# Cross-attention chain on one core: maxima scores two units ahead, PSUM places fixed by use

### What is the reference?

```python
def attention(q_in, k_in, heads):          # in each of the four layers
    q, k, v = q_in @ Wq + bq, k_in @ Wk + bk, k_in @ Wv + bv
    scores = einsum('bhqd,bhkd->bhqk', q, k) * scale + mask
    return einsum('bhqk,bhkd->bhqd', softmax(scores), v) @ Wo + bo

x = L0(x, ctx)    # 16 heads of 16, layer norm, then an MLP 256 -> 1024 -> 256 with gelu
x = L1(x, ctx)    # 32 heads of 8 on 8 key heads, a full additive float mask, layer norm
x = L2(ctx, x)    # x are the queries; keys are ctx and x (256), masked keys; rms norm and an MLP
x = L3(x, ctx)    # 16 heads of 16, gated residual, 128 keys
```

### Which lines change?

The scores for the maxima, the maxima and what follows them on ScalarE and GpSimd move one unit earlier: while unit n's scores less maxima are made, TensorE turns the maxima of unit n + 1 and makes the scores for the maxima of unit n + 2 (before: n and n + 1). In TensorE's program the first side steps of a unit go to its head, and the turned outputs of unit n - 2 stand before the turned maxima; VectorE's and ScalarE's programs are moved accordingly. `ps_d` is no longer taken in turn: its first bank holds the turned outputs and, beside them, the turned maxima of three units on; its second bank holds the weighted values. The division of unit n - 2 waits until the turned maxima of unit n + 1 have been copied out of its bank. The mask of a masked step is prepared three places earlier at the latest.

```diff
-        found[at].append(key)
+        found[min(at, places - 4) if key[0] == "MK" else at].append(key)
...
-        def att_bank(key):
-            return ps_d[att_use_of[key] % 2]
+        outputs_place, maxima_place = ps_d[0][:, 0:256], ps_d[0][:, 256:320].bitcast(BF16)
+        values_place = ps_d[1][:, 0:256]
...
 def turn_maxima(n):
     pe.wait_ge(m_ready.sem, m_ready.at(n))
-    d = att_take(("MT", n))
+    if n >= 1 and not is_masked(n - 1):
+        pe.wait_ge(mt_out.sem, mt_out.at(n - 1))
+    if n >= 4:
+        pe.wait_ge(ot_out.sem, ot_out.at(n - 4))
...
 def weighted_values(n):
-    d = att_take(("PV", n))
+    if n >= 1:
+        pe.wait_ge(pv_out.sem, pv_out.at(n - 1))
+    d = values_place
...
 def turn_outputs(n):
     pe.wait_ge(pv_out.sem, pv_out.at(n))
-    d = att_take(("OT", n))
+    if n >= 1:
+        pe.wait_ge(ot_out.sem, ot_out.at(n - 1))
+    if n + 2 < N and not is_masked(n + 2):
+        pe.wait_ge(mt_out.sem, mt_out.at(n + 2))
+    d = outputs_place
...
 # TensorE
+turn_maxima(0)
+for f in range(2):
+    scores_for_maxima(1, f)
 for n in range(N + 2):
-    if n < N and not is_masked(n):
-        turn_maxima(n)
-    if n + 1 < N:
+    for key in beside[n, 0] if n < N else ():
+        side_step(key)
+    if n >= 2:
+        turn_outputs(n - 2)
+    if n + 1 < N and not is_masked(n + 1):
+        turn_maxima(n + 1)
+    if n + 2 < N:
         for f in range(2):
-            scores_for_maxima(n + 1, f)
+            scores_for_maxima(n + 2, f)
     if n < N:
-        for key in beside[n, 0]:
-            side_step(key)
         if is_masked(n):
             turn_scores(n)
         else:
             scores_less_maxima(n)
-    if n >= 2:
-        turn_outputs(n - 2)
     if 1 <= n <= N:
         weighted_values(n - 1)
...
 # ScalarE
+def keep_maxima(n):
+    act.wait_ge(mt_full.sem, mt_full.at(n))
+    nc.scalar.activation(m_rows[:, n % 2, :], maxima_place, ACT.Copy).then_inc(*mt_out.rise(n))
...
-    if n < N and not is_masked(n):
-        (the same copy, of unit n, ahead of beside[n, 0])
     if n < N:
         for key in beside[n, 0]:
             side_step(key)
+        if n + 1 < N and not is_masked(n + 1):
+            keep_maxima(n + 1)
...
-    if is_masked(n + 1):
-        maxima_less_scores(n + 1)
     if n < N:
         for key in beside[n, 1]:
             side_step(key)
+    if is_masked(n + 2):
+        maxima_less_scores(n + 2)
...
 # VectorE
 def divide(n):
-    dve.wait_ge(ot_full.sem, ot_full.at(n))
+    if n + 3 < N and not is_masked(n + 3):
+        dve.wait_ge(mt_out.sem, mt_out.at(n + 3))
+    else:
+        dve.wait_ge(ot_full.sem, ot_full.at(n))
...
 for n in range(N + 2):
-    if n + 1 < N:
-        maxima(n + 1)
-    for h in range(2):
-        if h == 1 and n >= 2:
-            divide(n - 2)
-        for key in beside[n, h] if n < N else ():
-            side_step(key)
+    for key in beside[n, 0] if n < N else ():
+        side_step(key)
+    if n + 2 < N:
+        maxima(n + 2)
+    if n >= 2:
+        divide(n - 2)
+    for key in beside[n, 1] if n < N else ():
+        side_step(key)
...
 # GpSimd
-        if h == 0 and is_masked(n + 1):
-            scores_less_maxima(n + 1)
+        if h == 1 and is_masked(n + 2):
+            scores_less_maxima(n + 2)
```

More of the change, by code:

```diff
@@ L298, in is_masked @@
             return 0 <= n < N and layer_of(units[n][0]).float_mask
[L300 to L305, removed]
         halves = [(n, f) for n in range(N) for f in range(2)]
@@ L839, in side_step @@
                             last.then_inc(*s_full.rise(key))
-                def att_take(key):
-                    n = att_use_of[key]
-                    if n >= 2:
[L844 to L847, removed]
                 def scores_for_maxima(n, f):
@@ L871, in turn_maxima @@
                     pe.wait_ge(m_ready.sem, m_ready.at(n))
-                    d = att_take(("MT", n))
-                    nc.tensor.transpose(d[:, 0:64].bitcast(BF16), m_parts[:, n % 2, :], ident_b[:]).then_inc(
+                    if n >= 1 and not is_masked(n - 1):
+                        pe.wait_ge(mt_out.sem, mt_out.at(n - 1))
+                    if n >= 4:
+                        pe.wait_ge(ot_out.sem, ot_out.at(n - 4))
+                    nc.tensor.transpose(maxima_place, m_parts[:, n % 2, :], ident_b[:]).then_inc(
                         *mt_full.rise(n))
@@ L1126, in _ @@
                 act.wait_ge(*last_low(LAYERS[0], ("o",)))
+                keep_maxima(0)
                 for n in range(N + 1):
@@ L1131, in _ @@
                         load_columns(LAYERS[2])
-                    if n < N and not is_masked(n):
-                        act.wait_ge(mt_full.sem, mt_full.at(n))
-                        nc.scalar.activation(m_rows[:, n % 2, :], att_bank(("MT", n))[:, 0:64].bitcast(BF16),
-                                             ACT.Copy).then_inc(*mt_out.rise(n))
                     if n < N:
@@ L1151, in _ @@
                         width = layer_of(units[n - 1][0]).unit * 32
-                        nc.scalar.activation(o_t[:, (n - 1) % 2, 0:width], att_bank(("PV", n - 1))[:, 0:width],
+                        nc.scalar.activation(o_t[:, (n - 1) % 2, 0:width], values_place[:, 0:width],
                                              ACT.Copy).then_inc(*pv_out.rise(n - 1))
-                    if is_masked(n + 1):
-                        maxima_less_scores(n + 1)
                     if n < N:
@@ L1360, in maxima @@
                     for f in range(2):
+                        if is_masked(n - 2):
+                            dve.wait_ge(z_less[f].sem, z_less[f].at(n - 2))
                         dve.wait_ge(a_full.sem, a_full.at((n, f)))
@@ L1379, in divide @@
                         dve.wait_ge(bias_stored.sem, bias_stored.at("ok"))
-                    dve.wait_ge(ot_full.sem, ot_full.at(n))
-                    d = att_bank(("OT", n))[:, 0:U * 32].rearrange("p (h e) -> p h e", e=32)
+                    if n + 3 < N and not is_masked(n + 3):
+                        dve.wait_ge(mt_out.sem, mt_out.at(n + 3))
+                    else:
+                        dve.wait_ge(ot_full.sem, ot_full.at(n))
+                    d = outputs_place[:, 0:U * 32].rearrange("p (h e) -> p h e", e=32)
                     nc.vector.reciprocal(r_inv[:, n % 2, 0:U].unsqueeze(2), d[:, :, HD:HD + 1]).then_inc(*tick())
@@ L1439, in _ @@
                 maxima(0)
+                maxima(1)
                 for n in range(N + 2):
```

### What does the profiler show before the change?

How to read it: one execution, slowest core, us unless ns; L and a number is a source line. 1 busy time by engine, 2 the same in 40 slices (tenths; PEclk the granted TensorE clock), 3 DMA queues, 4 the chain that set the end, 5 groups by cost and what they waited for, 6 DMA issues and landing times.

```text
span 1276.7 us, 29206 instructions
## 1 busy us (share of the span) xinstructions
PE 978.4 (77%) x10976; PEld 852.4 (67%) x10976; DVE 763.3 (60%) x2903; ACT 612.4 (48%) x1483; POOL 481.2 (38%) x435
## 2 busy tenths in 40 slices
PE   2365777777888876767576785888888888889987
PEld 1255677766777765656565674777777777778765
DVE  3655565555457664756556564566666666557764
ACT  2043543454446765656455343545544544454543
POOL 2134343444344644544443232323323342442320
PEclk9577899999999997989888888999999999999998
DMA  3488145234442353345416534552552542347771
GB/s 103 109 186 191 39 108 125 81 95 106 78 93 51 67 116 60 77 91 109 95 45 147 137 87 109 118 113 78 133 124 77 109 100 66 77 108 158 175 158 43
DMA packets 117546, 132.21 MB, mean 104 GB/s; under 512 B 15760, under 2 KB 103840, under 8 KB 111648
## 3 DMA queue, kind: packets, MB, share of 16 engines
q1 hardware_dynamic: 81424, 97.90, 33.8%
q10 hardware_dynamic: 35984, 32.44, 11.2%
HBM read 91.76 MB, written 38.54 MB: 102 GB/s over the span
## 4 chain that ended last, share of the span: by engine, by line
PE 52%; DVE 15%; ACT 11%; DMA 9%; issue 6%; POOL 4%; ACTq 2%; SPq 1%; DVEq 0%; POOLq 0%
PE ps_s L715 28%; DMA c_lo<-ct 6%; PE ps_d L916 6%; PE ps_b L887 4%; PE ps_b L898 3%; PE ps_b L889 3%; PE ps_s L729 3%; PE ps_a L864 3%; DVE m_neg L1362 3%; ACT parts L1031 2%; PE ps_d L926 2%; ACT t L1047 2%; ACT t L978 2%; DVE t L1264 2%; ACT L1052 1%
## 5 line engine op out<-in xcount | busy, mean ns | idle before, releaser
L1141 ACT ACTIVATE probs<-ps_b 128x512 f32<-128x512 f32 x384 | 211.9, 595 | 202.2 <-PE ps_b L889 130.7
L1362 DVE TENSOR_REDUCE m_neg<-ps_a 128x4 f32<-128x512 f32 (+1 forms) x256 | 164.2, 683 | 42.6 <-PE ps_a L864 42.6
L887 PE MATMUL ps_b<-stacks 97*128 97x128 bf16 x1024 | 143.2, 229 | 43.6 <-ACT m_rows L1134 43.3
L1495 POOL TENSOR_TENSOR parts<-t,parts 128x512 bf16<-128x512 f32 x72 | 82.7, 1149 | 230.9 <-DVE parts L1274 230.9
L889 PE MATMUL ps_b<-m_rows,select 128*128 128x128 bf16 x1024 | 142.5, 229 | 0.0
L887 PEld LDWEIGHTS ps_b<-stacks 97*128 97x128 bf16 x1024 | 102.6, 103 | 58.3 <-ACT m_rows L1134 54.8
L864 PE MATMUL ps_a<-stacks 97*128 97x128 bf16 (+1 forms) x1280 | 122.9, 235 | 16.8 <-DVE m_neg L1352 13.0
L916 PE MATMUL ps_d<-probs,values 128*32 128x128 f32 x3072 | 130.5, 290 | 0.0
L1264 DVE SCALAR_TENSOR_TENSOR t<-ps_s,cols_L,parts 128x256 f32<-128x256 f32 (+1 forms) x104 | 45.8, 479 | 107.4 <-ACT parts L1031 107.4
L864 PEld LDWEIGHTS ps_a<-stacks 97*128 97x128 bf16 x1280 | 85.7, 100 | 30.9 <-DVE m_neg L1352 16.7
L889 PEld LDWEIGHTS ps_b<-m_rows,select 128*128 128x128 bf16 x1024 | 105.5, 103 | 0.2
(11 more groups left out here) (180 smaller groups left out, 2929.2 us busy)
## 6 DMA issues: line engine op xcount, KB each, us to landing
q_parts<-parts SPq DMA_DIRECT2D x32, 384.0 KB, 2.8
k_parts<-parts SPq DMA_DIRECT2D x32, 384.0 KB, 2.7
stacks<-q_parts SPq DMA_DIRECT2D x32, 384.0 KB
stacks<-k_parts SPq DMA_DIRECT2D x96, 128.0 KB
stacks<-k_parts SPq DMA_DIRECT2D x32, 384.0 KB
stacks<-q_parts SPq DMA_DIRECT2D x32, 256.0 KB
x_in<-x_after ACTq DMA_DIRECT2D x24, 256.0 KB, 8.2
x_tok<-x_after ACTq DMA_DIRECT2D x24, 256.0 KB, 6.1
```

Of the source, the lines that this page charges most:

```text
L887: nc.tensor.matmul(to, k_stack(i)[0:ROWS, k, (h0 + u) // layer.group, cut], q_stack(i)[0:ROWS, h0 + u, cut], start=True, stop=False)
L1141: nc.scalar.activation(probs[:, (2 * n + f) % 4, :], ps_b[f][:], ACT.Exp, scale=-1.0 if is_masked(n) and f else 1.0).then_inc(*b_out.rise( ...
L1362: nc.vector.tensor_reduce(out=m_neg[:, p, f * (U // 2):(f + 1) * (U // 2)], in_=ps_a[f][:].rearrange("p (h k) -> p h k", h=U // 2), axis=A ...
L1495: nc.gpsimd.tensor_tensor(out=parts[n % 2][0:rows_n, 2, 0:tiles, :], in0=temp(key)[0:rows_n, 0:tiles, :], in1=parts[n % 2][0:rows_n, 1, 0: ...
```

### How long did it take before?

| | |
|---|---|
| median of 3 runs | 1293.12 us (1274.16 to 1294.04) |
| profiled execution, its own time | 1278.46 us |
| its span | 1276.7 us |
| granted TensorE clock, mean | 0.914 |
| TensorE busy | 978.4 us (77%) |
| VectorE busy | 763.3 us (60%) |
| ScalarE busy | 612.4 us (48%) |
| GpSimd busy | 481.2 us (38%) |

### Faster or slower?

Change in run time: +2.7%.

The changed kernel takes 1317.3 us, the median of 4 runs (1307.16 to 1321.47), against 1283.98 us of the kernel before beside it: 1.0274 times, 95% interval 1.0144 to 1.0404. The kernel is slower, but this interval leaves open by how much; a second set of runs further down gives 1.025 times (1.0205 to 1.0296). The profiled execution has a span of 1305.3 us (before: 1276.7) at a mean granted clock of 0.905; it was the shortest of the four, 10 us under the median.

A forecast was written before the change was run, and what follows sets the result against it. The prediction took TensorE to set the pace where the change acts. From 1293.1 us it subtracted 45 us of waits and added 5 us for the masked layer: 1253, rounded to 1252 us, 8 times in 10 between 1220 and 1290.

The forecast's parts named there:

- nearly all of the 75.5 us of waits: TensorE's waits for the turned maxima and their copy, 43.3, 28.1 and 4.1 us, were to go nearly all from these places.
- 60% of it, 45 us: Share of the 75.5 us of TensorE waits taken as gained; the rest was to reappear partly as other waits.
- the masked layer costs 5 us net: In the 64 masked units, turned scores, maxima and division in series, at least 2.5 us each unit, were to cost 5 us net.
- the stacks, wanted a unit earlier: At the group boundaries, two waits of 3.8 us for the stacks might turn into some 25 us.
- The other side as a whole: Strongest way to a slower kernel: masked units 64 us longer and stacks some 25 us, against 75 us gained, about 1307 us.
- a stretch of 1 us in each masked unit: In the masked layer, the series of turned scores, maxima and division might lengthen each unit by 1 us, 64 us in all.

### Why was the prediction wrong?

The prediction was 1252 us, faster by 3%; measured were 1317.3 us, 1.0274 times the kernel before (1.0144 to 1.0404). The sum started from 1293.1 us, the median of three runs; four runs beside the changed kernel gave 1283.98.

**The main cause of the slower time is the new order of the programs, in the masked layer, L1, and in L2; the two units of lead add to it in L1, where they tie VectorE to TensorE's present unit.** In the profile L1 grew from 341.6 to 367.8 us (375.9 in a second profile of the changed kernel) and L2 from 373.1 to 395.4. With the masked units put back to one unit ahead and to the old order, the kernel takes 1.0014 times the kernel before (0.9979 to 1.005), and L1 343.7 us. With the lead alone put back, in the new order, L1 still takes 363.0 us: 19.3 us are the order's, 5 to 13 the lead's. By the medians of the whole kernel the two are nearer to each other: 17 us come back with the lead, 15 more with the order.

With a third pair of masked score buffers, which only loosens the tie, L1 takes 357.6 us, 10 or 18 us less than in the two profiles of the changed kernel. With the division alone put ahead of the maxima the kernel takes 1298.5 us, 19 less than changed. These gains don't add: the lead alone, the third pair and the division alone each shorten the same wait in L1, that of the turned outputs for the division, from 45.7 us to 30.2, 28.1 and 3.7.

In L2 the order costs most of the loss too: with the first side steps of each unit put back between the two kinds of scores, L2 takes 379.7 us instead of 395.4. That is one profile, but the four group steps that had lost most take 193.8 us in it, 192.8 before the change, and 209.9 to 213.8 in all six profiles that keep TensorE's new order there. The same edit made the kernel as a whole slower, 1357.09 us, so that no single order was best in all layers; and which of the moved places does the harm in L1 was not run one by one.

Point by point:

- *That nearly all of the 75.5 us of waits for the turned maxima and their copy go from these places.* Right: 10.8 us are left.
- *That 60% of it, 45 us, is gained.* This step failed. It took the waits for a sum over the kernel that can be bought back at one rate. L0 alone gained, 30.6 us, where the trace before has 25 us of these waits (21.5 and 3.6): TensorE's idle time there fell by 17 us, and 14 us more came from the same matmuls at a granted clock of 0.94 instead of 0.91, a term that the sum did not have. L2, where 18.1 and 10.8 us of such waits stood, lost 22.3 us. What the prediction left out of its sum, that the first side steps of a unit go to its head, puts both places of side steps next to each other on TensorE, with no attention work between them to cover ScalarE's and VectorE's part of them; and it puts the turned outputs right behind them, so that TensorE stands at the outputs until VectorE has done its side steps, its maxima and a division. The outputs wait 86.5 us after the change (1.0 before).
- *That the masked layer costs 5 us net.* The mechanism was named rightly (turned scores, then the maxima two units on, then the division), the size was not: L1 grew by 26.2 us. The term left out the order, which costs 19.3 us of L1 even with the masked units one ahead.
- *That the stacks, wanted a unit earlier, may cost some 25 us at the group boundaries*, given as part of the way to the other side. It came, smaller, and in L3 alone: the scores for the maxima wait 18.0 us there in five waits. The trace doesn't name what ended them; they stand at the first scores of five group steps, 8.8 to 11.2 us after the issue of that step's last load of its stacks, so the loads are the likely cause, and this was not run by itself. L3 grew by 6.8 us in all.
- *The other side as a whole, about 1307 us*, was near the measured time, but was thought far less likely than the gain. That it came so near is partly chance: it priced a stretch of 1 us in each masked unit (64 us), where 26.2 / 64 = 0.4 us came, it had no loss in L2, and it started from 1293.1 us.

The waits of the kernel before that the second point counts, first in L0 and then in L2 (L887 the scores less maxima, L873 the turned maxima):

```profile
PE ps_b L887 <- ACT m_rows L1134: 21.5, 18, 2.2
...
PE ps_d L873 <- DVE heads_out L1384: 3.6, 4, 1.6
```

```profile
PE ps_d L873 <- DVE heads_out L1384: 18.1, 21, 1.7
...
PE ps_b L887 <- ACT m_rows L1134: 10.8, 15, 2.2
```

The clock has a share in L2. TensorE does the same matmuls there in 324.0 us instead of 312.5, and the granted clock of the stretch is 0.91 instead of 0.96. So of L2's 22 us about half is idle time, and half is longer work, more of it done at 1.2 GHz, the lower of the two levels, instead of 2.4. In one piece of L2 TensorE worked 0.4 of 4.65 us, waiting for VectorE, and the 5.3 us of work behind it ran at a mean granted clock of 0.62; with the first side steps put back between the scores TensorE takes 313.6 us for L2, at 0.94. That the longer waits of the new order bring the lower clock fits both; no run holds the clock still, so it is not shown.

The Trainium skill says in "Perfetto Trace Analysis", section "Identifying Performance Opportunities", that a gap which keeps coming back on the engine that should be saturated can mean that there are too few buffers for the next tile. The runs agree for a part: a third pair of buffers won 10 of the 26 us that L1 had lost in one profile, 18 of 34 in the other. The rest it left: the order of the programs, which cost 19.3 us there, makes such gaps too.

The division waits until the maxima have been copied out of the bank that it shares with them; the reason is told in "PSUM — Partial Sum Buffer" of the Trainium skill, section "PSUM bank collisions raise a hardware error": two engines are not to be in one bank and the same partitions at once, even in other columns. No run here shows what would happen otherwise.

### What carries over to other kernels?

Where engines run in order, a transfer of work "one unit earlier" is also a new order: write down, for each engine, what now stands directly ahead of each wait, and read its cost layer by layer, since here the same change won 30.6 us in the layer with units of some 9 us and lost 26.2 and 22.3 us in the two with units of 5 to 6 us. Count the buffers that a deeper lead needs: with a lead of two units on two shared buffers the producer was tied to the unit that the consumer was just doing, and a third pair took 59.8 us of its waits down to 1.8. And a wait that goes when its last link is taken out (45.7 to 3.7 us for the division) proves little by itself: look at whether the stage became shorter (here by 6.6 us, less than two profiles of one kernel differ) and at the median of the whole kernel (18.8 us lower).

### What did the runs show that was not expected?

The same side steps that hurt L2 when they stand in one block helped L0: with them put back between the scores, L0 took 285.4 us, in one block 268.2, and 298.8 before the change. That would make about half of L0's gain the order's and not the lead's; but it is one profile, the longest run of its kernel, so this is not shown. In TensorE's own work the clock shows plainly: a matmul of the scores less maxima adds 0.11 us to the chain in one unit of L2, at a granted clock of 0.50, and 0.06 us in another, some 22 us later, at 1.00, the two levels of 1.2 and 2.4 GHz:

```profile
822.00 0.11 PE ps_b L878
...
844.56 0.06 PE ps_b L878
```
